# Weight slots at four distances from the rows they multiply, layer 0 four steps earlier: a two-layer conditional network on one Trainium2 core

## The chip, the cores and the metric

The kernel runs on one core of one Trainium2 chip (trn2). The metric is the device time of one execution in microseconds; lower is better. The kernel before has a median of 422.0 us over three executions (421.66, 422.0 and 437.12 us). A profiled execution took 422.17 us; its trace spans 420.4 us.

## What is computed

For 8 items of 256 tokens by 256 features, two residual layers:

```
# layer 0: a dense map plus a low-rank map mixed per item (8 experts of rank 16)
out  = x @ W_base.T + b_base
h    = einsum('btc,erc->bter', x, As)
lora = einsum('bter,eor,be->bto', h, Bs, w)
x    = x + out + lora * 2.0
# layer 1: a shared gated MLP plus the top 2 of 8 expert MLPs per item
mlp(x, g, u, d) = (gelu(x @ g) * (x @ u)) @ d        # 256 -> 1024 -> 256
x    = x + sum_over_top2(weight * mlp(x, expert)) + mlp(x, shared)
```

All inputs and outputs are float32.

## The kernel before

**Tiling.** The weights of both layers are the stationary operands (128 x 128), the activations of one item the moving ones (128 x 256). To keep float32 accuracy on the matrix unit every operand is split into a high part (rounded to fp32r) and the low rest, and each product is three matmuls: weight low times row high, weight high times row low, weight high times row high (`product`, lines 627 to 632). ScalarE makes the high parts (`ACT.Copy` into fp32r tiles), VectorE the low ones (`lo_part`, line 464).

**Loops.** The items go in four pairs. A pair is 24 steps: 8 chunks of the shared MLP (both items) and 16 expert quarters (4 per chosen expert, two experts per item). A step is 24 matmuls into `gate_ps` and `up_ps`, then, two steps later (`LAG`), 12 matmuls into `out_ps` (`down`). The order of the kinds is shared, quarter, quarter, repeated (`KINDS`); in the first pair it begins with two shared chunks (`FIRST_KINDS`), whose matmuls are written by passes so that they can start on the parts that are ready (`first_two_steps`, `gate_up_by_passes`).

**Slots.** A quarter is one DMA of 768 KB into one of four `w_raw` slots, from which ScalarE fills `w_hi` and VectorE `w_lo`, both tiles of four slots (`SPLIT`), quarter r in slot r % 4. A slot is 1536 floats, 6144 bytes of a partition, a multiple of 256. The layout is a plain sequence of tiles, with padding tiles named `..._offset`. In the built program the stationary tiles (`a`, `w0`, `s`, `w`; high and low) all begin at 32 modulo 256, every slice used by a matmul is a multiple of 512 bytes on, and the moving tiles (`x`, `mixed_b`, `x1`, `hid`) begin at 224. So the rows lie 192 modulo 256 beyond the weights in every matmul of the network. I call that the distance.

**Layer 0 of the next pair** is worked in between the steps of this one, at fixed steps: the mixed low-rank matrices and the splits of x at steps 3 and 4 (`X_STEP`), the low-rank product on the matrix unit after step 6 (`LORA_STEP`), `w0_make` and the split of the summed weight for item 0 at step 8 and item 1 at step 9 (`W_STEP`), the layer's matmuls after step 11 (`L0_STEP`), its result x1 at steps 13 and 14 (`X1_STEP`).

**Queues.** All DMAs are issued by SyncE in program order (`load_pair`). The x of the next pair is loaded ahead of quarter 4 (`load_x`, line 240). In the first pair it so stands behind the third shared chunk reload, which waits until VectorE has split an earlier chunk (`s_lo_done`).

**Start.** TensorE first runs matmuls on a zeroed bf16 tile (`keep_busy`), then the first pair's low-rank product, 7 more zero matmuls, layer 0 of the first pair (`first_layer0`), and five matmuls of real weights whose result is overwritten (`keep_steady`, lines 870 to 872). Those five take the weights 8 floats further on, so their distance is 160. Layer 0 needs the base weight (`base`, one DMA), which VectorE adds to the low-rank product (`w0_make`, line 481), and ScalarE splits (`w0_part`, line 325).

Of the kernel before, what the change touches and what calls it, by code (L numbers as in the profile page):

```python
# [6 lines left out]
def cond_resid_kernel(nc, x, small, base_wT, experts, shared, outT, B, E):  # L7
# [18 lines left out]
    P = 128  # L26
    H, T = x.shape[0] // B, x.shape[1]
    KH = H // P
    ITEMS = 2
# [25 lines left out]
    TOP = 8  # L55
    WARM, WARM_LORA, WARM_X_LO, STEADY = 15, 7, 3, 5
    X_STEP, LORA_STEP, W_STEP, L0_STEP, X1_STEP = 3, 6, 8, 11, 13

# [26 lines left out]
    with ctx:  # L85
# [6 lines left out]

        x_in = sb("x_in", [P, ITEMS * IC])
        small_in = sb("small_in", [P, B_AT + H])
        bias, mix = small_in[:, BIAS_AT:LOGITS_AT], sb("mix", [P, B])
        a_raw, b_raw = small_in[:, A_AT:BIAS_AT], small_in[:, B_AT:B_AT + H]
        base = sb("base", [P, KH * H])
        w0 = sb("w0", [P, 2, KH * H])
        x1 = sb("x1", [P, 2 * ITEMS * IC])
        sb("stationary_offset", [P, 16])  # L100
        a_hi, a_lo = sb("a_hi", [P, H], F32R), sb("a_lo", [P, H], F32R)
        w0_hi, w0_lo = sb("w0_hi", [P, 2, KH * H], F32R), sb("w0_lo", [P, 2, KH * H], F32R)
        sb("moving_offset", [P, 48])
        x_hi, x_lo = sb("x_hi", [P, ITEMS * IC], F32R), sb("x_lo", [P, ITEMS * IC], F32R)
        mixed_b_hi, mixed_b_lo = sb("mixed_b_hi", [P, 2 * H], F32R), sb("mixed_b_lo", [P, 2 * H], F32R)
        x1_hi, x1_lo = sb("x1_hi", [P, 2 * ITEMS * IC], F32R), sb("x1_lo", [P, 2 * ITEMS * IC], F32R)
# [7 lines left out]
        share, share_mix, route_w = (sb(n, [P, B, 2]) for n in ("share", "share_mix", "route_w"))  # L114
        idle = sb("idle", [P, T], BF16)

        s_raw = sb("s_raw", [P, CW])
        s_hi, s_lo = sb("s_hi", [P, CHUNKS, CW], F32R), sb("s_lo", [P, CHUNKS, CW], F32R)
        w_raw = sb("w_raw", [P, RAW, QW])
        w_hi, w_lo = sb("w_hi", [P, SPLIT, QW], F32R), sb("w_lo", [P, SPLIT, QW], F32R)  # L120
        gelu = sb("gelu", [P, 2, PT])
        hid = sb("hid", [P, 2, PT])
        sb("hid_offset", [P, 48])
        hid_hi, hid_lo = sb("hid_hi", [P, HB, PT], F32R), sb("hid_lo", [P, HB, PT], F32R)
        y = sb("y", [P, KH, PT])

        def bank(name):
# [44 lines left out]

        x_v = x.rearrange("(b k p) t -> p (b k) t", p=P, k=KH)
        outT_v = outT.rearrange("(k p) t -> p k t", p=P)
# [37 lines left out]
        def _(sp):  # L212
            numbers = top_e[:].rearrange("p b n -> p (b n)")

            def load_x(it):
                sp.wait_ge(x1_done, it * ITEMS)
                sp.dma_start(x_in[:].rearrange("p (n t) -> p n t", t=T),
                             x_v[:, cols(it * (ITEMS * KH), ITEMS * KH), :]).then_inc(x_loaded, 16)

            def load_first_x(i):  # L220
                sp.dma_start(x_in[:, i * IC:(i + 1) * IC].rearrange("p (k t) -> p k t", t=T),
                             x_v[:, i * KH:(i + 1) * KH, :]).then_inc(first_x_loaded[i], 16)

# [11 lines left out]
            def load_pair(it, first=False, last=False):  # L235
                for r in range(ROUTED):
                    if r == RAW + AHEAD and not first:

                        store_y(it - 1)
                    if r == RAW and not last:  # L240
                        load_x(it + 1)
                    item, choice = r // (2 * QUARTERS), r // QUARTERS % 2
                    if r % QUARTERS == 0:
                        if first and r == 0:
                            sp.wait_ge(chosen, 1)
                        elif first and item > 0:
                            sp.wait_ge(chosen, B)
                        e = sp.value_load(numbers[0:1, cols(it * (ITEMS * TOP) + item * TOP + choice, 1)],
                                          min_val=0, max_val=E - 1)
                        row = sp.snap(e * (QUARTERS * P))  # L250
                    if not first or r >= RAW:

                        sp.wait_ge(w_lo_done, it * ROUTED + (r - RAW + 1))
                    elif r == RAW - 1:
                        sp.wait_ge(s_lo_done, 2)
                    if first and r == 0:
                        sp.dma_start(w_raw[:, 0, 0:CW], experts[bass.ds(row, P), 0:CW]) \
                          .then_inc(first_half_w_loaded, 16)
                        sp.dma_start(w_raw[:, 0, CW:QW], experts[bass.ds(row, P), CW:QW]).then_inc(w_loaded[0], 16)
                    else:  # L260
                        sp.dma_start(w_raw[:, r % RAW, :], experts[bass.ds(row + (r % QUARTERS) * P, P), :]) \
                          .then_inc(w_loaded[r % RAW], 16)
                    if first and r % PER_S == PER_S - 1 and 2 + r // PER_S < CHUNKS:
                        load_shared(2 + r // PER_S)
# [3 lines left out]
            load_first_x(0)  # L268
            sp.dma_start(base[:].rearrange("p (k n) -> p k n", k=KH), base_wT.rearrange("(k p) n -> p k n", p=P)) \
              .then_inc(base_loaded, 16)  # L270
            load_first_x(1)
# [31 lines left out]
        def _(act):  # L303
# [46 lines left out]
            def quarter_part(it, r, known_free=False):  # L350
                act.wait_ge(w_loaded[r % RAW], it * (16 * ROUTED // RAW) + 16 * (r // RAW + 1))

                if r >= SPLIT:
                    act.wait_ge(down_done, it * STEPS + (step_of(it, r - SPLIT) + 1))
                elif not known_free:
                    act.wait_ge(down_done, it * STEPS + (step_of(it - 1, r - SPLIT + ROUTED) + 1 - STEPS))
                nc.scalar.activation(w_hi[:, r % SPLIT, :], w_raw[:, r % RAW, :], ACT.Copy).then_inc(w_hi_done, 1)  # L357

            def pair(it, first=False, last=False):
                for s, (is_shared, n) in enumerate(kinds_of(it)):  # L360
# [24 lines left out]
                    if not last:  # L385
                        for i in range(ITEMS):
                            if s == X_STEP + i:
                                mixed_b_part(it + 1, i)
                                x_part(it + 1, i)
                            if s == W_STEP + i:  # L390
                                w0_part(it + 1, i)
                            if s == X1_STEP + i:
                                x1_part(it + 1, i)
# [9 lines left out]
            act.wait_ge(routing, 2)  # L403
            nc.scalar.activation(shifted[:], shifted[:], ACT.Exp).then_inc(shifted_exp, 1)
            x_part(0, 0)
            nc.scalar.activation(table[:, 2:3], table[:, 3:4], ACT.Gelu_apprx_tanh)
            for i in range(ITEMS):
# [14 lines left out]
        def _(dve):  # L422
# [92 lines left out]
            def quarter_part(it, r):  # L515
                dve.wait_ge(w_hi_done, it * ROUTED + (r + 1))
                lo_part(w_lo[:, r % SPLIT, :], w_raw[:, r % RAW, :], w_hi[:, r % SPLIT, :]).then_inc(w_lo_done, 1)

# [26 lines left out]
            def pair(it, first=False, last=False):  # L545
                for s, (is_shared, n) in enumerate(kinds_of(it)):
# [33 lines left out]
                    if not last:  # L580
                        for i in range(ITEMS):
                            if s == X_STEP + i:
                                mixed_b_part(it + 1, i)
                                x_part(it + 1, i)
                            if s == W_STEP + i:
                                w0_make(it + 1, i)
                                w0_part(it + 1, i)
                            if s == X1_STEP + i:
                                x1_make(it + 1, i)
                                x1_part(it + 1, i)  # L590

            nc.vector.memset(idle[:], 0.0).then_inc(idle_set, 1)
            dve.wait_ge(a_loaded, 16)
# [32 lines left out]
        def _(pe):  # L626
# [79 lines left out]
            def step_products(it, s):  # L706
# [3 lines left out]
                if is_shared:  # L710
# [3 lines left out]
                i = n // (2 * QUARTERS)  # L714
                return w_hi[:, n % SPLIT, :], w_lo[:, n % SPLIT, :], [
                    (c * CW, slice(c * T, (c + 1) * T),
# [104 lines left out]
            def down(it, s):  # L821
# [7 lines left out]
                else:  # L829
                    i = n // (2 * QUARTERS)  # L830
                    hi, lo = w_hi[:, n % SPLIT, :], w_lo[:, n % SPLIT, :]
                    products = [(c * CW, c * T, i) for c in range(QC)]
# [33 lines left out]
            def keep_busy(n):  # L866
                for _ in range(n):
                    nc.tensor.matmul(out_ps[0][:, 0:T], idle[:, 0:P], idle[:], start=True, stop=True)

            def keep_steady(n):  # L870
                for _ in range(n):
                    nc.tensor.matmul(out_ps[0][:, 0:T], w0_hi[:, 0, 8:8 + P], x_hi[:, 0:T], start=True, stop=True)

# [5 lines left out]
            first_layer0()  # L879
            keep_steady(STEADY)  # L880
            pair(0, first=True)
# [50 lines left out]
```

## Time and profile before

| what | value |
|---|---|
| median of three executions | 422.0 us (421.66, 422.0, 437.12) |
| the profiled execution | 422.17 us |
| span of its trace | 420.4 us |
| TensorE matmuls | busy 99% of the span, 3630 of them |
| VectorE, ScalarE | busy 67% and 55% |
| TensorE granted clock | full in all 40 slices |
| DMA | 58.79 MB, mean 140 GB/s |

Of the 3630 matmuls, 2304 are of expert quarters (64 quarters of 36), 1152 of shared chunks (4 pairs of 8 chunks of 36), 48 of the low-rank product, 96 of layer 0, 25 on zeroes and 5 in `keep_steady`. The trace's time of one matmul (about 277 ns) is its latency. Matmuls overlap, so what counts is the time from one start to the next, here called the pitch. It is read from starts in the timeline, or from the number of matmuls in a long stretch that has no gap; the count of a stretch includes those that reach over its start, some two or three.

### The profile page before, as it was taken

To read this page: it belongs to the slowest core of one execution; us is meant where nothing else is said; L and a number is where in the kernel's file an instruction comes from. 1 tells how busy PE (TensorE), PEld (TensorE's weight loads), DVE (VectorE), ACT (ScalarE), POOL (GpSimd) and SP (SyncE) were. 2 spreads that over 40 slices of the span, in tenths; PEclk is the share of its full clock that TensorE was granted. 3 is DMA by queue.
4 is the path that set the end of the run, shared out by engine and by line. 5 is a ranking of instruction groups with operands and counts; after the bars stand their busy time and mean duration, and the time that the engine had idled before them with its cause. 6 is when DMAs were issued, how large, how long until landed. Compare 5 with 4: busy or idle time off the path is not lost.

```text
span 420.4 us, 9056 instructions
## 1 busy us (share of the span) xinstructions
PE 414.9 (99%) x3630; PEld 412.8 (98%) x3630; DVE 281.3 (67%) x365; ACT 229.7 (55%) x305; POOL 3.6 (1%) x8
## 2 busy tenths in 40 slices
PE   7999999999999999999999999999999999999997
PEld 6999999999999999999999999999999999999997
DVE  5889685877587576576567847577556666655653
ACT  7746654756557445464545745356545545554441
POOL 3000000000000000000000000000000000000000
PEclk9999999999999999999999999999999999999999
DMA  7744334446544244224544323424424643242001
GB/s 248 268 163 177 140 137 189 175 164 220 201 152 169 114 151 149 72 81 151 201 151 164 117 93 130 151 76 141 147 96 143 202 151 113 113 145 82 2 0 51
DMA packets 14662, 58.79 MB, mean 140 GB/s; under 512 B 1440, under 2 KB 4512, under 8 KB 14624
## 3 DMA queue, kind: packets, MB, share of 16 engines
q1 hardware_dynamic: 14624, 58.24, 39.7%
q8 instruction: 29, 0.48, 0.5%
q14 instruction: 9, 0.07, 0.1%
HBM read 56.14 MB, written 2.10 MB: 139 GB/s over the span
## 4 chain that ended last, share of the span: by engine, by line
PE 97%; DMA 1%; SPq 0%; DVE 0%; issue 0%; ACT 0%
PE gate_ps L630 10%; PE up_ps L632 10%; PE gate_ps L632 10%; PE up_ps L630 10%; PE up_ps L631 10%; PE gate_ps L631 10%; PE out_ps L632 9%; PE out_ps L630 9%; PE out_ps L631 9%; PE l_ps L630 2%; PE l_ps L632 2%; PE l_ps L631 2%; DMA base<-base_wT 1%; PE up_ps L814 1%; PE gate_ps L814 1%; PE l_ps L684 1%
## 5 line engine op out<-in xcount | busy, mean ns | idle before, releaser
L464 DVE TENSOR_TENSOR w_lo<-w_raw,w_hi 128x1536 fp32r<-128x1536 f32 (+1 forms) x65 | 112.4, 1729 | 9.1 <-ACT w_hi L357 9.1
L364 ACT ACTIVATE gelu<-gate_ps 128x512 f32<-128x512 f32 x96 | 57.0, 594 | 88.6 <-PE gate_ps L632 87.0
L357 ACT ACTIVATE w_hi<-w_raw 128x1536 fp32r<-128x1536 f32 x63 | 93.5, 1484 | 3.8 <-PE out_ps L632 3.8
L384 ACT ACTIVATE hid_hi<-hid 128x512 fp32r<-128x512 f32 x96 | 60.5, 631 | 61.4 <-DVE hid L555 37.6
L558 DVE SCALAR_TENSOR_TENSOR hid<-gelu,route_w,up_ps 128x512 f32<-128x512 f32 x64 | 47.7, 745 | 64.6 <-PE up_ps L632 41.8
L464 DVE TENSOR_TENSOR hid_lo<-hid,hid_hi 128x512 fp32r<-128x512 f32 x96 | 66.0, 687 | 18.7 <-ACT hid_hi L384 18.7
L630 PE MATMUL gate_ps<-x_hi,w_lo 128*128 128x256 f32 x248 | 68.6, 277 | 0.4 <-issue 0.4
L631 PE MATMUL up_ps<-x_lo,w_hi 128*128 128x256 f32 x248 | 68.6, 276 | 0.0
L631 PE MATMUL gate_ps<-x_lo,w_hi 128*128 128x256 f32 x248 | 68.6, 276 | 0.0
L632 PE MATMUL gate_ps<-x_hi,w_hi 128*128 128x256 f32 x248 | 68.5, 276 | 0.0
L632 PE MATMUL up_ps<-x_hi,w_hi 128*128 128x256 f32 x248 | 68.5, 276 | 0.0
L630 PE MATMUL up_ps<-x_hi,w_lo 128*128 128x256 f32 x248 | 68.5, 276 | 0.0
L630 PE MATMUL out_ps<-hid_hi,w_lo 128*128 128x256 f32 x224 | 62.0, 277 | 0.0
L631 PE MATMUL out_ps<-hid_lo,w_hi 128*128 128x256 f32 x224 | 61.9, 276 | 0.0
L632 PE MATMUL out_ps<-hid_hi,w_hi 128*128 128x256 f32 x224 | 61.9, 276 | 0.0
L630 PEld LDWEIGHTS gate_ps<-x_hi,w_lo 128*128 128x128 f32 x248 | 46.6, 188 | 0.6 <-issue 0.6
L630 PEld LDWEIGHTS up_ps<-x_hi,w_lo 128*128 128x128 f32 x248 | 46.6, 188 | 0.0
L632 PEld LDWEIGHTS gate_ps<-x_hi,w_hi 128*128 128x128 f32 x248 | 46.6, 188 | 0.0
L631 PEld LDWEIGHTS up_ps<-x_lo,w_hi 128*128 128x128 f32 x248 | 46.6, 188 | 0.0
L632 PEld LDWEIGHTS up_ps<-x_hi,w_hi 128*128 128x128 f32 x248 | 46.6, 188 | 0.0
L631 PEld LDWEIGHTS gate_ps<-x_lo,w_hi 128*128 128x128 f32 x248 | 46.6, 188 | 0.0
L630 PEld LDWEIGHTS out_ps<-hid_hi,w_lo 128*128 128x128 f32 x224 | 42.1, 188 | 0.0
(145 smaller groups left out, 851.0 us busy)
## 6 DMA issues: line engine op xcount, KB each, us to landing
w_raw<-experts SPq DMA_DIRECT2D x63, 768.0 KB, 4.4
s_raw<-shared SPq DMA_DIRECT2D x7, 384.0 KB, 3.0
outT<-y SPq DMA_DIRECT2D x7, 256.0 KB, 2.8
x_in<-x SPq DMA_DIRECT2D x3, 512.0 KB, 5.0
w_raw<-experts SPq DMA_DIRECT2D x2, 384.0 KB, 3.4
x_in<-x SPq DMA_DIRECT2D x2, 256.0 KB, 4.1
w_raw<-shared SPq DMA_DIRECT2D x1, 384.0 KB, 5.6
base<-base_wT SPq DMA_DIRECT2D x1, 256.0 KB, 4.6
```

The lines of the kernel that those rows point to most:

```text
L357: nc.scalar.activation(w_hi[:, r % SPLIT, :], w_raw[:, r % RAW, :], ACT.Copy).then_inc(w_hi_done, 1)
L364: nc.scalar.activation(gelu[:, s % 2, :], gate_ps[s % 2][:], ACT.Gelu_apprx_tanh) \
L384: nc.scalar.activation(hid_hi[:, s % HB, :], hid[:, s % 2, :], ACT.Copy).then_inc(hid_hi_done, 1)
L464: return nc.vector.tensor_tensor(out, value, hi.bitcast(F32), ALU.subtract)
L558: ins = nc.vector.scalar_tensor_tensor(hid[:, s % 2, :], gelu[:, s % 2, :], w, up_ps[s % 2][:], ALU.mult, ALU.mult)
L630: nc.tensor.matmul(out, wl, xh, start=start, stop=False, skip_group_check=items_share_bank)
L631: nc.tensor.matmul(out, wh, xl, start=False, stop=False, skip_group_check=items_share_bank)
L632: return nc.tensor.matmul(out, wh, xh, start=False, stop=stop, skip_group_check=items_share_bank)
L684: ins = nc.tensor.matmul(l0_ps[i][:, m * T:(m + 1) * T], w0_part[:, i, w], x_part[:, c], start=n == 0 and m == 0 and k == 0, stop=n == len ...
L814: ins = nc.tensor.matmul(ps[s % 2][:, out], weights[:, w], x(k)[x_part], start=number == 0 and g == 0 and k == 0, stop=number == len(passe ...
```

## The change

- **Slots.** `w_hi` and `w_lo` become tiles of four slots of 1540 floats, of which 1536 are used. With new padding ahead of them slot 0 begins at 0 modulo 256, slot 1 at 16, slot 2 at 32, slot 3 at 48. The rows that meet them (`x1`, `hid`) still begin at 224, so the distances are 224, 208, 192 and 176.
- **Other tiles** are laid out anew. `a` with `mixed_b` and `s` with `x1` and `hid` keep the distance 192. `x_hi`, `x_lo` now begin at 128 and `w0_hi`, `w0_lo` at 224, which makes 160 for layer 0. The zeroed tile lies in `y`, whose first use comes later.
- **Steps.** Low-rank product after step 5 (6 before), the weights of both items of layer 0 at step 5 (8 and 9), layer 0 after step 7 (11), x1 at steps 9 and 10 (13 and 14).
- **Start.** `keep_steady` and its five matmuls are gone. The Gelu table is loaded ahead of the first split of x instead of behind it.
- **Loads.** x and the base weight are stored so that a partition's share of an item, or of the weight, is one run of 2 KB (two runs of 1 KB before).
- **First pair.** The next pair's x is loaded ahead of quarter 3 instead of quarter 4.

```diff
-    WARM, WARM_LORA, WARM_X_LO, STEADY = 15, 7, 3, 5
-    X_STEP, LORA_STEP, W_STEP, L0_STEP, X1_STEP = 3, 6, 8, 11, 13
+    WARM, WARM_LORA, WARM_X_LO = 15, 7, 3
+    X_STEP, LORA_STEP, W_STEP, L0_STEP, X1_STEP = 3, 5, 5, 7, 9
...
-        w_hi, w_lo = sb("w_hi", [P, SPLIT, QW], F32R), sb("w_lo", [P, SPLIT, QW], F32R)
+        sb("w_hi_offset", [P, 56])
+        w_hi = sb("w_hi", [P, SPLIT, QW + 4], F32R)
+        sb("w_lo_offset", [P, 48])
+        w_lo = sb("w_lo", [P, SPLIT, QW + 4], F32R)
         gelu = sb("gelu", [P, 2, PT])
         hid = sb("hid", [P, 2, PT])
-        sb("hid_offset", [P, 48])
+        sb("hid_offset", [P, 40])
         hid_hi, hid_lo = sb("hid_hi", [P, HB, PT], F32R), sb("hid_lo", [P, HB, PT], F32R)
         y = sb("y", [P, KH, PT])
+        idle = y[:, 0, 0:T // 2].bitcast(BF16)
...
-                    if r == RAW and not last:
+                    if r == (RAW - 1 if first else RAW) and not last:
                         load_x(it + 1)
...
-            sp.dma_start(base[:].rearrange("p (k n) -> p k n", k=KH), base_wT.rearrange("(k p) n -> p k n", p=P)) \
-              .then_inc(base_loaded, 16)
+            sp.dma_start(base[:], base_wT).then_inc(base_loaded, 16)
...
-                            if s == W_STEP + i:
+                            if s == W_STEP:
                                 w0_part(it + 1, i)
...
             nc.scalar.activation(shifted[:], shifted[:], ACT.Exp).then_inc(shifted_exp, 1)
+            nc.scalar.activation(table[:, 2:3], table[:, 3:4], ACT.Gelu_apprx_tanh)
             x_part(0, 0)
-            nc.scalar.activation(table[:, 2:3], table[:, 3:4], ACT.Gelu_apprx_tanh)
...
-                            if s == W_STEP + i:
+                            if s == W_STEP:
                                 w0_make(it + 1, i)
                                 w0_part(it + 1, i)
...
-            def keep_steady(n):
-                for _ in range(n):
-                    nc.tensor.matmul(out_ps[0][:, 0:T], w0_hi[:, 0, 8:8 + P], x_hi[:, 0:T], start=True, stop=True)
...
             first_layer0()
-            keep_steady(STEADY)
```

Three places show how instructions move. On TensorE at the end of the first pair's layer 0 (`l_ps` is the accumulator of layer 0, `w_hi` there its weight `w0_hi`, `gate_ps` and `up_ps` those of the first step), before:

```order
L868 MATMUL out_ps<-idle 128x256 x3
L684 MATMUL l_ps<-x_lo,w_hi 128x256 x4
L872 MATMUL out_ps<-x_hi,w_hi 128x256 x5
L747 MATMUL gate_ps<-x_hi,s_hi 128x256 x2
L747 MATMUL up_ps<-x_hi,s_hi 128x256 x2
```

and after:

```order
L870 MATMUL out_ps<-y 128x256 x3
L686 MATMUL l_ps<-x_lo,w_hi 128x256 x4
L749 MATMUL gate_ps<-x_hi,s_hi 128x256 x2
L749 MATMUL up_ps<-x_hi,s_hi 128x256 x2
L749 MATMUL gate_ps<-x_lo,s_hi 128x256 x2
```

The five matmuls of line 872 are gone; the first step follows layer 0 at once.

On the queue of SyncE in the first pair (quarters 2 and 3, the shared chunk 3, the x of the second pair), before:

```order
L227 DMA s_raw<-shared 128x768
L261 ISA
L261 DMA w_raw<-experts 128x1536
L261 ISA
L261 DMA w_raw<-experts 128x1536
L227 DMA s_raw<-shared 128x768
L217 DMA x_in<-x 128x4x256
```

and after:

```order
L230 DMA s_raw<-shared 128x768
L264 ISA
L264 DMA w_raw<-experts 128x1536
L221 DMA x_in<-x 128x2x512
L264 ISA
L264 DMA w_raw<-experts 128x1536
L230 DMA s_raw<-shared 128x768
```

The x load has moved past one quarter and one shared chunk.

On VectorE in the first pair from step 5 on (`w<-l_ps,base` is `w0_make`, `w_lo<-w,w_hi` the low part of the layer-0 weight), before:

```order
L558 SCALAR_TENSOR_TENSOR hid<-gelu,route_w,up_ps 128x512
L464 TENSOR_TENSOR s_lo<-s_raw,s_hi 128x768
L464 TENSOR_TENSOR hid_lo<-hid,hid_hi 128x512
L558 SCALAR_TENSOR_TENSOR hid<-gelu,route_w,up_ps 128x512
L464 TENSOR_TENSOR w_lo<-w_raw,w_hi 128x1536
L464 TENSOR_TENSOR hid_lo<-hid,hid_hi 128x512
L555 TENSOR_TENSOR hid<-gelu,up_ps 128x512
```

and after:

```order
L466 TENSOR_TENSOR s_lo<-s_raw,s_hi 128x768
L466 TENSOR_TENSOR hid_lo<-hid,hid_hi 128x512
L483 TENSOR_TENSOR w<-l_ps,base 128x512
L466 TENSOR_TENSOR w_lo<-w,w_hi 128x512
L483 TENSOR_TENSOR w<-l_ps,base 128x512
L466 TENSOR_TENSOR w_lo<-w,w_hi 128x512
L560 SCALAR_TENSOR_TENSOR hid<-gelu,route_w,up_ps 128x512
L466 TENSOR_TENSOR w_lo<-w_raw,w_hi 128x1536
```

The four operations of layer 0 now stand together between the low part of step 5's `hid` and the `hid` of step 6.

## Rows read from the trace of the kernel before

**Rows 1.** The page: busy time, share of the span and instructions of each engine.
```profile
PE 414.9 (99%) x3630; PEld 412.8 (98%) x3630; DVE 281.3 (67%) x365; ACT 229.7 (55%) x305; POOL 3.6 (1%) x8
```

**Rows 2.** Stretches: length, busy time (count) of PE, PEld, DVE, ACT, POOL, clock, DMA.
```profile
12.00:34.00 22.00, 22.00 (x189) 22.00 (x188) 18.49 (x42) 13.84 (x22) 0.00 (x0) 1.00 0.60 223
36.00:417.50 381.50, 381.49 (x3367) 381.29 (x3365) 252.69 (x295) 204.88 (x265) 0.00 (x0) 1.00 0.38 132
```

**Rows 3.** Timeline of TensorE at the start: start, length, line, tiles, count.
```profile
8.66 0.62 PE L684 MATMUL l_ps<-x_lo,w_hi 128*128 128x256 f32 x4
9.12 0.62 PE L684 MATMUL l_ps<-x_hi,w_lo 128*128 128x256 f32 x4
...
10.48 0.50 PE L868 MATMUL out_ps<-idle 128*128 128x256 bf16 x3
10.74 0.72 PE L684 MATMUL l_ps<-x_lo,w_hi 128*128 128x256 f32 x4
11.30 0.75 PE L872 MATMUL out_ps<-x_hi,w_hi 128*128 128x256 f32 x5
11.88 0.40 PE L747 MATMUL gate_ps<-x_hi,s_hi 128*128 128x256 f32 x2
```

**Rows 4.** Timeline of TensorE around 35 us; brackets hold idle time.
```profile
34.38 0.28 PE L632 MATMUL out_ps<-hid_hi,w_hi 128*128 128x256 f32 x1
35.07 0.36 PE L630 MATMUL gate_ps<-x_hi,w_lo 128*128 128x256 f32 x1 [0.41 <-issue]
```

**Rows 5.** Timeline of SyncE, ScalarE and VectorE ahead of that gap.
```profile
14.04 1.45 SPq L261 DMA_DIRECT2D w_raw<-experts  x2
...
26.20 0.43 SPq L217 DMA_DIRECT2D x_in<-x  x1
...
30.68 0.63 ACT L318 ACTIVATE x_hi<-x_in 128x512 fp32r<-128x512 f32 x1 [2.32 <-DMA x_in<-x]
...
31.70 1.48 ACT L357 ACTIVATE w_hi<-w_raw 128x1536 fp32r<-128x1536 f32 x1
...
33.21 1.76 DVE L464 TENSOR_TENSOR w_lo<-w_raw,w_hi 128x1536 fp32r<-128x1536 f32 x1 [0.57 <-ACT w_hi L357]
```

**Rows 6.** The chain that ended last, its first microseconds: start, length, what.
```profile
2.11 4.55 DMA base<-base_wT
6.68 0.70 DVE w L481
7.41 0.64 ACT w_hi L325
```

**Rows 7.** Timeline of VectorE, ScalarE and GpSimd at the start.
```profile
5.17 0.63 ACT L318 ACTIVATE x_hi<-x_in 128x512 fp32r<-128x512 f32 x1 [0.53 <-DMA x_in<-x]
...
5.82 1.28 ACT L406 ACT_TABLE_LOAD   x1
...
5.95 1.27 POOL L298 TENSOR_TENSOR x_lo<-x_in,x_hi 128x512 fp32r<-128x512 f32 x1 [1.80 <-ACT x_hi L318]
6.09 0.16 DVE L451 FIND_INDEX8 top_e<-top,prob 128x8 uint32<-128x8 f32 x1
...
10.29 0.81 ACT L334 ACTIVATE x_hi<-x 128x256 fp32r<-128x256 f32 x2 [0.40 <-DVE x L491]
```

**Rows 8.** Timeline of VectorE and ScalarE: layer-0 weight, and steps 4 and 5 later.
```profile
49.80 0.69 DVE L481 TENSOR_TENSOR w<-l_ps,base 128x512 f32<-128x512 f32 x1
50.52 0.63 ACT L325 ACTIVATE w_hi<-w 128x512 fp32r<-128x512 f32 x1 [1.44 <-DVE w L481]
51.18 0.69 DVE L464 TENSOR_TENSOR w_lo<-w,w_hi 128x512 fp32r<-128x512 f32 x1 [0.70 <-ACT w_hi L325]
...
134.92 0.48 DVE L474 SCALAR_TENSOR_TENSOR mixed_b_lo<-small_in,mix,mixed_b_hi 128x256 fp32r<-128x256 f32 x1
138.40 0.69 DVE L464 TENSOR_TENSOR hid_lo<-hid,hid_hi 128x512 fp32r<-128x512 f32 x1
...
138.72 0.60 ACT L364 ACTIVATE gelu<-gate_ps 128x512 f32<-128x512 f32 x1 [1.25 <-PE gate_ps L632]
```

## What I expect of the change, before it is run

> **What bounds the kernel now.** I read the page first: TensorE is busy 99% of the span, VectorE and ScalarE are far from it [rows 1]. So the time is the number of matmuls times their pitch, plus the gaps. Next I read stretches, since a mean hides stages. From 36 to 417.5 us there are 3367 matmuls in 381.5 us; less the 2.4 that reach over the start (some 0.28 us of latency at such a pitch), the pitch is 381.5 / 3364.6 = 113.4 ns. From 12 to 34 us there are 189 in 22 us, also with no gap: 22 / 186.6 = 117.9 ns [rows 2]. It is the same instruction, at the same granted clock of 1.00 and the same distance of 192. So one distance has two pitches, 4.5 ns apart. I call them the quick and the slow pitch.
>
> Then the timeline, for where one becomes the other. Layer 0 at 8.66 us runs quick (four matmuls in 0.46 us). After the bf16 matmuls and the short wait around 10.7 us the four at 10.74 start a slow series, and the five at distance 160 that come next don't end it: 11.88 - 11.30 = 0.58 us, 117 ns each [rows 3]. It ends at a gap: a matmul at 34.38 us, the next at 35.07 us, idle between [rows 4], and from 36 us to the end all is quick and without a gap [rows 2]. A pitch, once taken, is thus kept for long, over every change of weights, rows and accumulators.
>
> The gap has a plain cause. The next pair's x is issued at 26.20 us, and ScalarE waits 2.32 us for it, until 30.68. All its later work is pushed back: the high part of quarter 3 starts at 31.70 us, so VectorE's low part ends at 33.21 + 1.76 = 34.97 us [rows 5], and that is what step 6 waited for.
>
> At the start the chain of waits goes through the base weight (issued at 2.11 us, landed 4.55 us later), `w0_make` and the split, up to layer 0 at 8.09 us [rows 6].
>
> **The change, part by part**, against the profiled execution's 422.17 us.
>
> *keep_steady removed.* Five matmuls at 117 ns: 0.58 us less [rows 3], if what follows is ready. The first step needs ScalarE's x1 of item 0, which ended at 10.29 + 0.81 = 11.1 us [rows 7]. Its next needs end some 0.1 us and more ahead of the time at which TensorE now asks for them, so I count the whole.
>
> *The x load past quarter 3.* SyncE issues quarters 2 and 3 from 14.04 us on; the two take 1.45 us from the start of the first to the end of the second, since the second waits for its slot, and the x issue (0.43 us) fits in that wait [rows 5]. The load lands near 20 us, ScalarE's 2.32 us go, and so does the gap: 35.07 - 34.38 - 0.12 = 0.57 us less [rows 4, 5]. It would be nothing if something else held step 6. The next candidate is the low-rank product, now after step 5. It needs the low part of the second mixed matrix, behind VectorE's splits for step 4. I put its end at about 34.4 us less what the start gives, just about when TensorE comes. A wait of 0 to 0.5 us can come back; I take 0.
>
> *Base weight in 128 runs of 2 KB, table load first.* The table's 1.28 us moves ahead of x's split, which then ends at about 6.7 instead of 5.8 us [rows 7]. x's low part on GpSimd (1.27 us) would end at about 7.95 us, needed only 4 matmuls into layer 0. What stays is the base weight. Should it land sooner, `w0_make` can begin once VectorE has chosen the experts, at 6.09 + 0.16 = 6.25 us instead of 6.68 [rows 6, 7]. Bounds 0 and 0.43 us; fewer, longer runs help a queue that other loads share, but by how much no row shows. I take 0.2 us, the middle.
>
> *Steps 5, 5, 7, 9.* No work is added; it is crowded. Both items' layer-0 weights in step 5 cost VectorE 2 x (0.69 + 0.63 + 0.69) = 4.0 us with the waits on ScalarE [rows 8]. In the second pair that would begin at 138.40 + 0.69 = 139.1 us and end at 143.1. What queues behind it is `hid` of step 6 (3 us late) and step 6 is a shared chunk, with no quarter to split. TensorE next waits for that `hid` to free `up_ps` for step 8, and by then it has to do 12 matmuls each for up 6, down 4, gate 7, up 7, down 5 and gate 8 and 24 of layer 0, 96 x 0.113 = 10.9 us after gate 6 was ready for ScalarE (138.7 us), so at 149.6 [rows 8]. That is 6 us of cover: nothing. The low-rank product stands where gate 6 began, 12 matmuls earlier, at 137.4 us; its matrix is ready at 134.92 + 0.48 = 135.4 [rows 8]. Nothing either.
>
> *Distances.* Here the trace doesn't show what changes. At 192 both pitches occur; at 160 the five matmuls ran at 117 ns, inside a slow series [rows 3]. I bound it by the two pitches, and from below by the matmuls on zeroes, which are bf16 and lie at distance 0: three of them took 0.50 us of which the last's latency is 0.28, so (0.50 - 0.28) / 2 = 0.110 us [rows 3]. One slot serves 576 matmuls. At the slow pitch a slot costs 576 x 4.5 ns = 2.6 us, at the bf16 pitch it gains 576 x 3.4 ns = 2.0 us; layer 0's 96 cost at most 0.4 us. I take 0 for all, the row for 192, because three new distances lie within 32 bytes of it, and because the kernel kept the quick pitch for 3367 matmuls.
>
> *How long the slow series lasts.* If the first step is slow again and nothing ends it until about 35 us, that is as before. Quick from the start would save about 200 x 4.5 ns = 0.9 us. I take 0: a change of slot may do what the gap did.
>
> Sum: 422.17 - 0.58 - 0.57 - 0.2 = 420.8 us. The median of before is 0.2 us below the profiled execution, so 420.7 us.
>
> **Rivals.**
>
> *A. The slow pitch stays to the end.* Its one end in this trace came with a gap, and the change removes that gap. Then 3367 matmuls cost 4.5 ns more, 15.1 us: 435.8 us, slower. For it: 186 matmuls in a row kept the slow pitch [rows 2], and of the three executions shown one took 437.12 us, 15.1 us above the median, which is just what a whole run at the slow pitch makes. Against it: the changes of distance every 12 to 24 matmuls, which this trace never had but for five matmuls. It decides if slow matmuls number over about 9.7 us / 4.5 ns = 2160.
>
> *B. The pitch depends on the slot.* The two pitches look like a meeting of two reads, weights and rows, whose place in time depends on addresses. Then some of the distances 224, 208, 176 are slow. One such slot: 423.3 us; three: 428.5 us. For it: the quantity that is changed. Against: nothing measured, 16 to 32 bytes.
>
> *C. Some distances are quicker than 113.4 ns.* At the bf16 pitch three slots save 1728 x 3.4 ns = 5.9 us: 414.8 us; all 3600 fp32 matmuls save 12.2 us: 408.5 us. For it: the bf16 row lies below. Against: its weight load is of another type, and the quick pitch never fell below its value in 381 us, as if it were a floor.
>
> The Trainium skill, "TensorE: Matmul & The Clock Gate", section "Back-to-back issue gap", gives N / 2.4 + 2.5 ns for isolated warm matmuls, 109 ns for 256 columns. An estimate by it for the 3600 fp32 matmuls is 3600 x 4.2 ns = 15 us less, near 406 us; the trace agrees for the bf16 matmuls (110 ns) and not for the fp32 ones (113.4 and 117.9 ns). The same page, in "Step-by-step: what each phase is for", says that the streaming operand and the weight load have read ports of their own, so that loading the next tile takes no bandwidth from the running matmul. By that, no distance would matter, and the change would be worth its other parts alone.
>
> *D. A new wait in the first pair* (the low-rank product, or `hid` of step 6 there): up to about 1.3 us, which takes back what was gained: 422.0 us. It isn't priced apart in the chances, since it stays within 2%.
>
> **How the numbers follow.** Measurement of this kernel can tell about 2% from no change: below 413.6 or above 430.4 us. The forecast (quick pitch nearly throughout, D included) has 0.56; its own range is 419.3 to 422.3 us. B has 0.17, mostly 423 to 429, with 0.04 above 430.4. A has 0.15. C has 0.12, of which 0.05 lies below 413.6. So faster 0.05, slower 0.15 + 0.04 = 0.19, within 2% 0.76. The range leaves out A and the far part of C: 414 to 434 us.
>
> **What would show it.** Right: from 40 us on 113.4 ns in the stretches for every slot; no idle TensorE between 12 and 417 us; ScalarE's wait for x gone; the first step some 0.8 us earlier than 11.88 us. Wrong by A: 117.9 ns from 36 us on, some 3240 matmuls in 381.5 us in place of 3367. Wrong by B: pitch of one kind of step differs with the quarter, in a pattern of four. Wrong by C: more than 3367 matmuls in that stretch. Wrong in the start: the base weight lands no sooner than 4.5 us after its issue. Wrong in the steps: TensorE idle ahead of the low-rank product or of `up_ps` at step 8.

## The result, and the profile after

| | before | after |
|---|---|---|
| median of the executions | 423.5 us | 429.53 us |
| lowest to highest | 421.66 to 437.12 | 429.53 to 429.57 |
| profiled execution, span | 422.17, 420.4 us | 429.53, 427.7 us |

The kernel before takes either 421.7 to 424.6 us or 436.4 to 438.2 us (20 and 17 of 37 executions made beside the experiments), and every ratio below is taken to its quick ones. By that measure the changed kernel is slower: its ratio is 1.0165, 95% interval 1.0125 to 1.0205. It has no such spread, 0.04 us over four executions. The mean of those 37 executions of the kernel before is 429.4 us, so the changed kernel loses the quick time and not the average.

The page of the kernel after, its first lines:

```profile
span 427.7 us, 9046 instructions
PE 423.8 (99%) x3625; PEld 421.7 (99%) x3625; DVE 281.9 (66%) x365; ACT 230.4 (54%) x305; POOL 4.0 (1%) x8
```

TensorE has five matmuls fewer than in [rows 1] and is busy 9 us longer. The stretches of the kernel after, with the columns of [rows 2]:

```profile
12.00:34.00 22.00, 22.00 (x194) 22.00 (x193) 20.64 (x45) 15.68 (x24) 0.00 (x0) 1.00 0.63 221
36.00:424.50 388.50, 388.50 (x3351) 388.50 (x3350) 250.47 (x292) 205.09 (x264) 0.00 (x0) 1.00 0.38 130
```

From 36 us to the end TensorE has no gap, at the full clock, and a mean pitch of 388.5 / 3348.6 = 116.0 ns, between the 113.4 and 117.9 of [rows 2]. The timeline shows what this mean hides. These are the first matmuls of consecutive groups in the third pair (a group of `gate_ps` and `up_ps` is 24 matmuls, one of `out_ps` 12):

```profile
208.92 0.28 PE L632 MATMUL gate_ps<-x_hi,w_lo 128*128 128x256 f32 x1
211.64 0.28 PE L632 MATMUL out_ps<-hid_hi,w_lo 128*128 128x256 f32 x1
213.06 0.28 PE L632 MATMUL gate_ps<-x_hi,w_lo 128*128 128x256 f32 x1
215.91 0.28 PE L632 MATMUL out_ps<-hid_hi,s_lo 128*128 128x256 f32 x1
217.28 0.28 PE L632 MATMUL gate_ps<-x_hi,s_lo 128*128 128x256 f32 x1
220.00 0.28 PE L632 MATMUL out_ps<-hid_hi,w_lo 128*128 128x256 f32 x1
221.37 0.28 PE L632 MATMUL gate_ps<-x_hi,w_lo 128*128 128x256 f32 x1
224.21 0.28 PE L632 MATMUL out_ps<-hid_hi,w_lo 128*128 128x256 f32 x1
225.63 0.28 PE L632 MATMUL gate_ps<-x_hi,w_lo 128*128 128x256 f32 x1
228.46 0.28 PE L632 MATMUL out_ps<-hid_hi,s_lo 128*128 128x256 f32 x1
```

The quarter at 208.92 us is in slot 2 (distance 192): 24 matmuls in 2.72 us, 113.3 ns. The one at 213.06 is in slot 3 (176): 2.85 us, 118.8 ns. The shared chunk at 217.28 (192): 2.72 us, 113.3 ns. Slot 0 at 221.37 (224): 2.84 us, 118.3 ns. Slot 1 at 225.63 (208): 2.83 us, 117.9 ns. It is a pattern of four, the same in each pair, which is what the prediction named as the sign of rival B.

The first step begins 0.80 us sooner than in [rows 3], and ScalarE no longer waits for the x of the second pair [rows 5]. Timeline of TensorE, ScalarE and VectorE after:

```profile
6.16 1.30 DVE L483 TENSOR_TENSOR w<-l_ps,base 128x512 f32<-128x512 f32 x2
...
11.08 0.40 PE L749 MATMUL gate_ps<-x_hi,s_hi 128*128 128x256 f32 x2
...
27.53 0.62 ACT L320 ACTIVATE x_hi<-x_in 128x512 fp32r<-128x512 f32 x1
```

`w0_make` starts at 6.16 us instead of 6.68. The base weight lands 3.4 us after its issue instead of 4.55 [rows 6], so it is no longer waited for. These lines of the DMA part of two pages, first of the kernel after, then of experiment 4, show it:

```profile
base<-base_wT SPq DMA_DIRECT2D x1, 256.0 KB, 3.4
...
base<-base_wT SPq DMA_DIRECT2D x1, 256.0 KB, 3.6
```

The second line speaks against the runs of 2 KB as the cause. Experiments 2, 4 and 5 load the weight in runs of 1 KB, as the kernel before does, and it landed after 3.3, 3.6 and 3.3 us. Experiment 7 and the 64-byte kernel of experiment 6 load it in runs of 2 KB, and it landed after 4.5 and 4.6 us. So the landing differs from execution to execution, and no run shows a gain by longer runs.

### The profile page after: what moved, and what is told of

Its sections match the earlier page's. It is cut to its first block, busy times and chain, and to the rows that moved or that the text cites. A ratio compares the mean times of both kernels' runs of the same rounds, so it can differ in the third digit from the quotient of the medians.

```text
span 427.7 us, 9046 instructions
## 1 busy us (share of the span) xinstructions
PE 423.8 (99%) x3625; PEld 421.7 (99%) x3625; DVE 281.9 (66%) x365; ACT 230.4 (54%) x305; POOL 4.0 (1%) x8
## 4 chain that ended last, share of the span: by engine, by line
PE 99%; DVE 0%; issue 0%
PE gate_ps L632 10%; PE gate_ps L634 10%; PE up_ps L634 10%; PE up_ps L633 10%; PE up_ps L632 10%; PE gate_ps L633 10%; PE out_ps L632 9%; PE out_ps L634 9%; PE out_ps L633 9%; PE l_ps L632 2%; PE l_ps L634 2%; PE l_ps L633 2%; PE out_ps L870 1%; PE up_ps L816 1%; PE gate_ps L816 1%; PE l_ps L686 1%
## 5 line engine op out<-in xcount | busy, mean ns | idle before, releaser
L632 PE MATMUL gate_ps<-x_hi,w_lo 128*128 128x256 f32 x248 | 69.7, 281 | 0.0
L634 PE MATMUL gate_ps<-x_hi,w_hi 128*128 128x256 f32 x248 | 69.4, 280 | 0.0
L634 PE MATMUL up_ps<-x_hi,w_hi 128*128 128x256 f32 x248 | 69.4, 280 | 0.0
L632 PE MATMUL out_ps<-hid_hi,w_lo 128*128 128x256 f32 x224 | 62.9, 281 | 0.0
L634 PEld LDWEIGHTS out_ps<-hid_hi,w_hi 128*128 128x128 f32 x224 | 42.3, 189 | 0.0
```

The costliest lines, as they stand in the source:

```text
L632: nc.tensor.matmul(out, wl, xh, start=start, stop=False, skip_group_check=items_share_bank)
L634: return nc.tensor.matmul(out, wh, xh, start=False, stop=stop, skip_group_check=items_share_bank)
```

## The experiments

**1. The slots packed again, all else as after.**

```diff
-        sb("w_hi_offset", [P, 56])
-        w_hi = sb("w_hi", [P, SPLIT, QW + 4], F32R)
-        sb("w_lo_offset", [P, 48])
-        w_lo = sb("w_lo", [P, SPLIT, QW + 4], F32R)
+        w_hi = sb("w_hi", [P, SPLIT, QW], F32R)
+        w_lo = sb("w_lo", [P, SPLIT, QW], F32R)
...
-        sb("hid_offset", [P, 40])
+        sb("hid_offset", [P, 48])
```

> The kernel after with the four slots of w_hi and w_lo packed again, all at distance 192; layer 0 stays at 160, steps and start as after. Theory D (the pitch goes by the distance between weights and rows): quarters at 113.3 ns in every slot, 429.5 less 576 x (5.2 + 4.5 + 0.2 + 5.5 ns) = 8.9 us, so 420.7 us. Theory L (the crowded layer-0 steps or the new tile order cost the time, not the slots): 429 us still. Theory K (the slow pitch is kept once taken, and the changes of distance are what ended it): about 435 us.

Measured: 420.73 us median (420.47 to 421.04, five executions), ratio to the kernel before 0.9930 (0.9903 to 0.9957). Stretches of this kernel:

```profile
12.00:34.00 22.00, 22.00 (x195) 22.00 (x196) 20.63 (x45) 15.69 (x24) 0.00 (x0) 1.00 0.61 223
70.00:400.00 330.00, 330.00 (x2913) 330.00 (x2912) 216.65 (x248) 179.51 (x230) 0.00 (x0) 1.00 0.40 136
```

330 / 2910.6 = 113.4 ns. Theory D held to 0.1 us, and L fell: with the same steps, start, tile order and loads as the kernel after, but packed slots, 8.8 us are gone. Theory K's 435 us didn't come either: here the quick pitch is there from the first step on. The rest of the change comes to the 420.8 us of the prediction's sum, but in part by luck, as two terms that it put at nothing offset each other. There is no slow series at the start (195 matmuls between 12 and 34 us instead of 189, some 0.7 us less), and layer 0 at distance 160 costs some 0.3 us.

**2. The slots alone, on the kernel before.**

```diff
-        w_hi, w_lo = sb("w_hi", [P, SPLIT, QW], F32R), sb("w_lo", [P, SPLIT, QW], F32R)
+        sb("w_hi_offset", [P, 56])
+        w_hi = sb("w_hi", [P, SPLIT, QW + 4], F32R)
+        sb("w_lo_offset", [P, 48])
+        w_lo = sb("w_lo", [P, SPLIT, QW + 4], F32R)
...
-        sb("hid_offset", [P, 48])
+        sb("hid_offset", [P, 40])
```

The zeroed tile lies in `y` here too, as in the kernel after.

> The kernel before with only the slots of w_hi and w_lo set 16 bytes further apart at distances 224, 208, 192, 176; keep_steady, steps, loads and layer 0 at 192 stay. Theory D: quarters at 118.5, 117.9, 113.5 and 118.8 ns by slot, about 8.9 us over the 422 us of before: 431 us, the same in each execution. Theory L: 422 us. Theory K: 422 us or less, since each change of distance ends the slow series.

Measured: 431.19 us median (430.91 to 431.7), ratio 1.019 (1.016 to 1.0221). Theory D again; L's 422 us and K's 422 us or less fell. The stretch from 36 to 424.5 us has just as many matmuls as the kernel after, 3351:

```profile
36.00:424.50 388.50, 388.50 (x3351) 388.50 (x3350) 251.78 (x293) 205.22 (x265) 0.00 (x0) 1.00 0.38 130
```

None of its executions is near 437 us either: a kernel with the four distances gives up the quick time and loses the slow one.

**3. Every distance 192, on the kernel after** (slots packed as in 1, and in addition):

```diff
-        x_hi, x_lo = sb("x_hi", [P, ITEMS * IC], F32R), sb("x_lo", [P, ITEMS * IC], F32R)
...
+        x_hi, x_lo = sb("x_hi", [P, ITEMS * IC], F32R), sb("x_lo", [P, ITEMS * IC], F32R)
         base = sb("base", [P, KH * H])
         w0 = sb("w0", [P, 2, KH * H])
+        sb("w0_offset", [P, 16])
         w0_hi, w0_lo = sb("w0_hi", [P, 2, KH * H], F32R), sb("w0_lo", [P, 2, KH * H], F32R)
+        sb("x1_offset", [P, 48])
```

> The kernel after with every distance at 192, layer 0 too. Theory D alone: 0.3 us less than with layer 0 at 160 (72 matmuls at 117.4 ns become 113.3), 420.4 us in every execution. Theory K: nothing but chance ends a slow series, there is no gap and no excursion to another distance, so executions differ: some near 420 us, some up to 435 us.

Measured: nine executions, five at 420.03 to 420.67 us and four at 435.88 to 436.42. The profiled one was slow:

```profile
70.00:400.00 330.00, 330.00 (x2805) 330.00 (x2803) 209.97 (x241) 173.06 (x221) 0.00 (x0) 1.00 0.40 137
```

330 / 2802.6 = 117.7 ns over the whole stretch, at distance 192 and full clock. Theory D alone, with 420.4 us in every execution, fell: at one distance there are two pitches. Theory K has its two groups of times here. The profiled execution is slow from its first step to its end. That the five others were quick all the way fits their times, but none of them was profiled.

**4. TensorE's gap taken away, on the kernel before.**

```diff
-                    if r == RAW and not last:
+                    if r == (RAW - 1 if first else RAW) and not last:
                         load_x(it + 1)
```

> The kernel before with only the x of the second pair loaded ahead of quarter 3 in the first pair, which should take away TensorE's gap at 34.4 us; all distances 192 but for the five matmuls of keep_steady. If the gap was what ended the slow pitch, the slow series goes on and most executions take about 436 us. If it ends by itself or by something else, 421.4 us (0.6 us less than 422.0).

Measured: 436.57 us median, all six executions between 436.11 and 436.78; ratio 1.0315 (1.0293 to 1.0337). The gap of [rows 4] is not there in the profiled execution: the first matmul of step 6 starts 0.12 us after the one before it. The pitch stays at 330 / 2801.6 = 117.8 ns:

```profile
34.00 0.28 PE L632 MATMUL out_ps<-hid_hi,w_hi 128*128 128x256 f32 x1
34.12 0.28 PE L630 MATMUL gate_ps<-x_hi,w_lo 128*128 128x256 f32 x1
...
70.00:400.00 330.00, 330.00 (x2804) 330.00 (x2803) 212.09 (x246) 173.81 (x224) 0.00 (x0) 1.00 0.39 134
```

In the trace of the kernel before, the slow series ends at the gap [rows 2, 4]; here there is no gap, and it doesn't end. That fits the gap as what ended it, but the count of executions is thin evidence. Of the 14 executions of the kernel before beside this one, 10 were slow as well, so six slow ones in a row may be chance. Nor does a gap always bring the quick pitch: in experiment 2 TensorE is idle for 1.2 us ahead of step 6, and the matmuls at 192 behind that step run at 117.8 ns.

**5. The same, with layer 0 alone at distance 160.**

```diff
-        sb("moving_offset", [P, 48])
+        sb("moving_offset", [P, 40])
         x_hi, x_lo = sb("x_hi", [P, ITEMS * IC], F32R), sb("x_lo", [P, ITEMS * IC], F32R)
+        sb("mixed_b_offset", [P, 8])
```

> The kernel before with the x load ahead of quarter 3 (as in before_xload, which stayed at the slow pitch to the end, 436.6 us) and, besides, the rows of layer 0 moved 32 bytes down, so that layer 0 alone has distance 160. Theory R (a stretch at another distance lets the next stretch at 192 begin at the quick pitch): slow until the first layer 0 in the steps at about 62 us, quick from then on: 436.6 - 3100 x 4.45 ns = 422.8 us, in every execution. Theory G (only an idle gap of TensorE ends a slow series): 436.6 us.

Measured: 420.8 us median (seven executions, five at 420.56 to 420.99, the others 422.65 and 423.41), ratio 0.9966 (0.9937 to 0.9994). Theory G's 436.6 us didn't come in any execution. Theory R's 422.8 us is about what two executions took. Five were quicker, and the profiled one shows why: the first step is already quick. Its layer 0 is at 160 in the start too, and the edit moves the five matmuls of `keep_steady`, which come between the two, from 160 to 128.

```profile
11.48 0.40 PE L748 MATMUL gate_ps<-x_hi,s_hi 128*128 128x256 f32 x2
11.71 0.39 PE L748 MATMUL up_ps<-x_hi,s_hi 128*128 128x256 f32 x2
```

That the two at 422.65 and 423.41 us became quick only at the first layer 0 in the steps fits their times but is not shown, since they were not profiled. So this trace has no slow series that ended. The 64-byte kernel of experiment 6 has many that ended without a gap, and there G is refuted.

**6. The slots at other distances.** Four kernels, each the kernel after with another spacing of the slots (`QW + 16` for 64 bytes, `QW + 2` for 8, `QW + 1` for 4 with the first slot 6 or 5 floats into its tile), one execution each.

> The kernel after with slots 64 bytes further apart instead of 16: distances 192, 128, 64 and 0. Theory D says nothing of the sizes but that slot 0 runs at 113.3 ns. If 113.3 ns is a floor of the weight load, no slot is quicker; if two reads meet at most distances and 192 is where they miss, the other three are at 117 to 119 ns or more: 429.5 us or above. If the time a read takes grows as the rows come close, distance 0 is the worst.

> The kernel after with slots 8 bytes further apart: distances 192, 184, 176 and 168. By theory D slot 2 has what slot 3 of the kernel after had at 176, 118.8 ns. If the border lies in 16-byte lines, 184 and 176 are alike; if the quick pitch needs the exact distance, all three are at 117 to 119 ns: 429 to 430 us.

> The kernel after with slots 4 bytes apart: distances 200, 196, 192 and 188. 192 at 113.4 ns, 208 and 184 were slow (117.8 and 118.3). If lines of 16 bytes decide, the weights at 24 and 28 (200, 196) lie in the line before 32 and are slow like 208, while 192 and 188 (weights at 32 and 36, same line) differ from 184 (40, the same line too) only if something finer decides. If only the exact 192 is quick, three slots are at about 118 ns: 428 us.

> The kernel after with slots 4 bytes apart at distances 172, 168, 164 and 160. Known: 176 at 118.8 ns, 168 at 113.5 to 114.0 ns (map8), 160 at 117.4 ns (layer 0). If the quick window around 168 is some bytes wide, 172 or 164 is quick too; if it is a point, three slots are at about 118 ns: 428 us.

Measured: 435.3 us (64 bytes), 427.34 (8 bytes), 431.73 (200 to 188) and 430.47 (172 to 160). The sizes are read as above, from the first matmul of a quarter's 24 and the first of the `out_ps` group behind it. Timelines of TensorE: 8 bytes, slots 3 (168) and 1 (184):

```profile
212.21 0.28 PE L631 MATMUL gate_ps<-x_hi,w_lo 128*128 128x256 f32 x1
214.94 0.28 PE L631 MATMUL out_ps<-hid_hi,s_lo 128*128 128x256 f32 x1
...
224.54 0.28 PE L631 MATMUL gate_ps<-x_hi,w_lo 128*128 128x256 f32 x1
227.38 0.28 PE L631 MATMUL out_ps<-hid_hi,s_lo 128*128 128x256 f32 x1
```

The kernel from 172 to 160, slots 2 (164) and 0 (172):

```profile
209.34 0.28 PE L634 MATMUL gate_ps<-x_hi,w_lo 128*128 128x256 f32 x1
212.18 0.28 PE L634 MATMUL out_ps<-hid_hi,w_lo 128*128 128x256 f32 x1
...
221.89 0.28 PE L634 MATMUL gate_ps<-x_hi,w_lo 128*128 128x256 f32 x1
224.76 0.28 PE L634 MATMUL out_ps<-hid_hi,w_lo 128*128 128x256 f32 x1
```

The kernel from 200 to 188, slots 3 (188) and 1 (196):

```profile
214.47 0.28 PE L633 MATMUL gate_ps<-x_hi,w_lo 128*128 128x256 f32 x1
217.31 0.28 PE L633 MATMUL out_ps<-hid_hi,s_lo 128*128 128x256 f32 x1
...
227.01 0.29 PE L633 MATMUL gate_ps<-x_hi,w_lo 128*128 128x256 f32 x1
229.88 0.28 PE L633 MATMUL out_ps<-hid_hi,s_lo 128*128 128x256 f32 x1
```

64 bytes: slot 2 (64) in the first pair; then, in the third pair, slot 3 (0), the shared chunk (192) behind it and slot 0 (192):

```profile
29.85 0.28 PE L630 MATMUL gate_ps<-x_hi,w_lo 128*128 128x256 f32 x1
32.57 0.28 PE L630 MATMUL out_ps<-hid_hi,w_lo 128*128 128x256 f32 x1
...
215.76 0.28 PE L630 MATMUL gate_ps<-x_hi,w_lo 128*128 128x256 f32 x1
218.63 0.28 PE L630 MATMUL out_ps<-hid_hi,s_lo 128*128 128x256 f32 x1
220.04 0.28 PE L630 MATMUL gate_ps<-x_hi,s_lo 128*128 128x256 f32 x1
222.88 0.28 PE L630 MATMUL out_ps<-hid_hi,w_lo 128*128 128x256 f32 x1
224.29 0.28 PE L630 MATMUL gate_ps<-x_hi,w_lo 128*128 128x256 f32 x1
227.01 0.28 PE L630 MATMUL out_ps<-hid_hi,w_lo 128*128 128x256 f32 x1
```

| distance | us for 24 matmuls | ns |
|---|---|---|
| 192 | 2.72 | 113.3 |
| 168 | 2.73 | 113.8 |
| 208, 224 | 2.83, 2.84 | 117.9, 118.3 |
| 128, 184, 188, 200 | 2.84 | 118.3 |
| 164, 176 | 2.84, 2.85 | 118.3, 118.8 |
| 160 | 2.82 | 117.5 |
| 64 | 2.83, at times 2.72 | 117.9, at times 113.3 |
| 0, 172, 196 | 2.87 | 119.6 |

No distance is quicker than 192, so rival C has nothing for it. The quick pitch at 192 is a point, not a window: 4 bytes to either side cost 5 to 6 ns. Lines of 16 bytes explain nothing here, since the weights of 192 and 188 begin in the same one.

The last group of lines holds two surprises. At 64-byte spacing the shared chunk, at 192, takes 2.84 us as well, 118.3 ns, and the quarter at 192 soon behind it 2.72 us. Between them lie only 12 matmuls of `out_ps` at distance 64, and no gap. So a slow series can end without a gap, and what comes before a stretch at 192 decides its pitch. Over the whole trace of this kernel, the stretches at 192 were quick after 64 (15 of 15), slow after 0 (15 of 15) and mostly slow after 128 (13 of 18). In the kernel after, all 49 that follow 176, 208 or 224 are quick.

The other surprise is distance 64 itself. Of its 32 groups of matmuls, each kept the pitch of the stretch at 192 ahead of it: four came from a quick one and ran at 113.3 to 113.5 ns, as the quarter at 29.85 us does, and 28 came from a slow one and ran at 117.5 to 117.7 ns. So the table holds what each distance showed in its place in these kernels, and a second pitch can't be ruled out for the others.

**7. Rows moved along with the shared weights, expert slots left.** Slots packed, 8 floats of padding ahead of `x1_hi`, 56 ahead of `w_hi`, 56 ahead of `hid_hi`.

> Slots packed, but rows and shared weights moved 32 bytes up: rows at 0 modulo 256, shared weights at 64 (distance 192), expert slots at 32 as in the kernel before (distance 224). Theory D: shared chunks at 113.4 ns, quarters in all four slots at 118.5 ns, 2304 x 5.1 ns = 11.8 us over slots192: 432.5 us. Theory W (the address of the weights alone decides, 32 is the good one): quarters at 113.3 ns and shared chunks at 118 ns, 426 us.

Measured: 433.59 us. Timeline, a shared chunk, then slots 2 and 3 of the experts:

```profile
207.41 0.28 PE L632 MATMUL gate_ps<-x_hi,s_lo 128*128 128x256 f32 x1
210.13 0.28 PE L632 MATMUL out_ps<-hid_hi,w_lo 128*128 128x256 f32 x1
211.55 0.28 PE L632 MATMUL gate_ps<-x_hi,w_lo 128*128 128x256 f32 x1
214.39 0.28 PE L632 MATMUL out_ps<-hid_hi,w_lo 128*128 128x256 f32 x1
215.81 0.28 PE L632 MATMUL gate_ps<-x_hi,w_lo 128*128 128x256 f32 x1
218.65 0.28 PE L632 MATMUL out_ps<-hid_hi,s_lo 128*128 128x256 f32 x1
```

The shared chunk, now at 64 with rows at 0, takes 2.72 us; the quarters, where they were (32) but 224 from the rows, 2.84 us. Theory W fell: it is the distance, not the address of the weights. The 1.1 us over theory D's 432.5 us fit stretches at 192 that stayed slow: of the 34 that follow matmuls at 224, 23 were quick.

**8. Every distance 168.** As experiment 3, with every weight tile begun 6 floats (24 bytes) later.

> The kernel all192 with every weight tile begun 24 bytes later, so that every distance is 168 instead of 192. In map8 the slot at 168 ran at 113.5 to 114.0 ns, coming each time from 176, a slow distance, or from 192. If 168 has one pitch only: 420.4 us in every execution, a better layout than 192. If it has the two pitches of 192 (113.3 and 117.8 ns): executions near 420 and near 436 us, as all192. If it was quick only for coming from another distance: 436 us.

Measured: seven executions, four at 420.09 to 420.22 us and three at 431.87 to 432.0; ratio 0.9949 (0.9933 to 0.9965). So 168 has two pitches like 192, and its slow one is less slow. The profiled execution was slow:

```profile
70.00:400.00 330.00, 330.00 (x2831) 330.00 (x2831) 211.91 (x242) 175.28 (x224) 0.00 (x0) 1.00 0.40 137
```

330 / 2828.6 = 116.7 ns.

## Why the prediction was wrong

**keep_steady removed, base weight and table load: the sum right, by luck.** Worked out 0.58 + 0.2 us; the first step came 0.80 us sooner. But the 0.52 us by which `w0_make` moved are not the change's: with the loads of the kernel before, in experiment 2, it starts at 6.22 us, just as early. There the first step begins at 11.42 us, so the new start is worth 0.34 us beside it, not 0.58. Layer 0 loses the rest: from its start to the first step it takes 3.53 us, and 3.21 in experiment 2 less `keep_steady`. Part of that is x's low part, which the table load pushed back: GpSimd ended it at 8.13 us, not at 7.95 as worked out, and the matmuls that read it start at 8.18. The first step then waits too, which the prediction put at nothing: its first eight matmuls take 1.12 us, against 0.94 at the slow pitch.

**The x load past quarter 3: right in what it does on ScalarE, wrong in one assumption.** The wait and the gap are gone. That the load's issue fits in SyncE's wait was wrong by about a microsecond: its row took 1.84 us instead of 0.43, and quarter 3 is issued at 16.18 us, about a microsecond later than before. It cost nothing, as it is split only at 28.53 us. Timeline of SyncE and ScalarE after:

```profile
14.15 1.84 SPq L221 DMA_DIRECT2D x_in<-x  x1
16.18 0.34 SPq L264 DMA_DIRECT2D w_raw<-experts  x1
...
28.53 1.48 ACT L359 ACTIVATE w_hi<-w_raw 128x1536 fp32r<-128x1536 f32 x1
```

**Steps 5, 5, 7, 9: right.** TensorE has no gap from 12 to 34 us or from 36 us on, so rival D's wait is not there, and experiment 1, which has these steps, takes 420.73 us.

**How long the slow series lasts: put at 0, and wrong.** The prediction let the slow pitch last until about 35 us, as before. The kernel after is quick from about 12 us on wherever the distance is 192: 194 matmuls between 12 and 34 us, though quarters at 224 and 208 fall in that stretch, and 195 in experiment 1, against 189 in [rows 2]. Experiment 1 shows the size, some 0.7 us.

**Distances: the step that failed.** The term for the slots was put at 0 and measured 8.8 us. "I take 0 for all, the row for 192, because three new distances lie within 32 bytes of it, and because the kernel kept the quick pitch for 3367 matmuls." Nearness says nothing: 188 and 196 are as slow as 176 and 208 or slower (experiment 6). And the 3367 matmuls were all at 192, so they bore on no other distance. The five matmuls at 160, the only row with another one, had the slow pitch, and I set them aside as part of a slow series. Here the forecast should have gone by the nearest row and not by the best one. Rival B, with 428.5 us for three slow slots, had it; the runs put the slots at 118.3, 117.9 and 118.8 ns, so 576 x (5.0 + 4.6 + 5.5) = 8.7 us instead of 7.8, and layer 0 at 160 adds some 0.3 us.

**Rival A** named something real: in experiment 4, which has no gap, the profiled execution keeps the slow pitch to its end. In the kernel after it did not last: the quick pitch is there in the first step, ahead of any slot, and each return from a slow slot to 192 is quick. "[A] change of slot may do what the gap did" is right for the return to 192 and says nothing of what the slots themselves cost.

**Rival C** is refuted for the fifteen distances tried: none showed a pitch below 113.3 ns.

**The page cited.** By "TensorE: Matmul & The Clock Gate" of the Trainium skill, section "Step-by-step: what each phase is for", weight load and moving rows read by ports of their own, so that loading weights takes no read bandwidth from the running matmul. The prediction drew from this that no distance would matter. That doesn't hold here: the same instructions with packed and with spread slots take 420.73 and 429.53 us.

**What stays open.** Why two pitches exist at one distance, and why only 192, 168 and 64 showed the quick one. That the reads of weights and rows meet at a phase that depends on the distance would be a cause, but no run shows the reads. Nor is it settled what brings a run back to the quick pitch. After one and the same distance the return to 192 was quick in one kernel and not always in another (after 224: all in the kernel after, 23 of 34 in experiment 7). After 160 it was slow in the start of the kernel before and quick in that of experiment 1. How a run gets its pitch in the start is open too.

## What to carry to other kernels

Where TensorE is busy all the time, read the pitch of its matmuls by stretch and by kind, not their latency or its busy share. Two values of one instruction at one clock pointed to layout and to a kept state here. Treat the distance of the two operands as a parameter to be measured to the 4 bytes, never as something that varies smoothly. And when a kernel has two times, look for what picks one before removing a stall, and don't take a single profile for the kernel: the landing of the base weight and the slow series at the start both came out differently in traces of kernels whose code for them is the same. The steadiest quick versions here (420.73 and 420.8 us, none of their 12 executions near 437) keep 192 for nearly all matmuls and put layer 0, under 3% of them, at 160.

## What I had not expected of the hardware

- One matmul form (128 x 128 by 256 columns, fp32r) at the same granted clock and the same distance has two steady pitches, 113.3 and 117.8 ns at 192, 113.3 to 113.8 and 116.7 ns at 168. At one distance throughout, it was seen to hold the slow one from the first step to the end, over 400 us (experiments 3, 4 and 8), and the quick one for over 380 us [rows 2].
- At distance 64 the matmuls kept the pitch of the stretch at 192 ahead of them, 113.3 to 113.5 or 117.5 to 117.7 ns, in 32 groups of 32.
- A shift of one operand by 4 bytes, from 192 to 188 or 196, costs 5 to 6 ns per matmul.
- In the trace of the kernel before, the slow series ends at a stall (0.69 us from one start to the next). Had it gone on, the 3367 matmuls behind it would have taken 15 us more; the six executions without the stall took 436.1 to 436.8 us. How far that is the stall's doing is open, as 10 of the 14 executions of the kernel before beside them were as slow.
